# One load of four release steps in place of four loads, ahead of GpSimd's row gathers

**Trace summary.** One profiled execution on the slowest core, in us unless ns is written; L12 is line 12 of the kernel. 1 busy time (PEld: TensorE's weight loads), 2 busy tenths in 40 slices (PEclk: granted clock), 3 DMA queues, 4 the chain that ended last, 5 costly groups with the idle time before them and its releaser, 6 DMA issues. The chain is left out here.

```text
span 1489.6 us, 30544 instructions
## 1 busy us (share of the span) xinstructions
PE 1175.3 (79%) x6192; PEld 946.9 (64%) x6193; DVE 996.3 (67%) x2854; ACT 499.2 (34%) x1969; POOL 692.2 (46%) x782
## 2 busy tenths in 40 slices
PE   4996699999999878666672799999991799999900
PEld 4664466666666656444451688888881689999800
DVE  6565388888888867665674588899965234444378
ACT  2453233333333322221121655555521123333301
POOL 1001765666666566666621457676753011111175
PEclk9898599999999998787795799999995799999955
DMA  6062678888888777676757534334413972222155
GB/s 194 30 109 78 142 238 247 238 240 249 249 253 246 234 221 224 207 213 197 222 149 218 195 125 135 127 134 139 143 53 129 343 257 70 70 70 70 61 166 179
DMA packets 219212, 255.70 MB, mean 172 GB/s; under 512 B 57205, under 2 KB 193016, under 8 KB 215640
## 3 DMA queue, kind: packets, MB, share of 16 engines
q1 hardware_dynamic: 177464, 140.79, 30.0%
q0 software_dynamic: 30992, 103.79, 24.1%
q10 hardware_dynamic: 10640, 9.86, 2.1%
HBM read 139.69 MB, written 114.67 MB: 171 GB/s over the span
## 5 line engine op out<-in xcount | busy, mean ns | idle before, releaser
L738 POOL DMA_INDIRECT rows<-node_rows,srcT x391 | 389.0, 995 | 217.5 <-PE pO L1048 107.6
L1048 PE MATMUL pO<-rows,pw 128*128 x1184 | 337.2, 416 | 33.5 <-DVE pw L819 29.4
L835 DVE SCALAR_TENSOR_TENSOR acc<-acc,rsc,pO 128x257 f32<-128x257 f32 x592 | 281.0, 475 | 60.2 <-PE pO L1048 29.9
L1048 PEld LDWEIGHTS pO<-rows,pw 128*128 128x128 f32 x1184 | 216.5, 202 | 78.7 <-issue 51.7
L1408 PE MATMUL pW_<-W_again,aT 128*128 128x256 f32 x800 | 183.1, 383 | 0.4 <-DVE res L1476 0.4
L1408 PEld LDWEIGHTS pW_<-W_again,aT 128*128 128x128 f32 x800 | 149.8, 192 | 19.5 <-DVE res L1476 0.7
L1854 POOL DMA_DIRECT2D ys_rows<-ye x64 | 34.5, 539 | 238.0 <-DVE ye L1805 238.0
L1744 ACT ACTIVATE hT<-pHe,b 128x128 f32<-128x128 f32 x256 | 73.0, 368 | 192.8 <-PE pHe L1770 174.8
L1770 PEld LDWEIGHTS pHe<-xeT,w1e 128*128 128x128 f32 x1024 | 127.4, 196 | 13.7 <-DVE w1e L1795 10.5
L1770 PE MATMUL pHe<-xeT,w1e 128*128 128x128 f32 x1024 | 128.1, 279 | 9.9 <-DVE xeT L1788 9.9
L1779 PE MATMUL pYe<-w,hT 128*128 x512 | 122.1, 382 | 1.2 <-issue 0.6
(11 more groups left out here) (332 smaller groups left out, 1929.1 us busy)
## 6 DMA issues: line engine op xcount, KB each, us to landing
agg_rows<-acc SPq DMA_DIRECT2D x296, 256.0 KB
w<-in_ffn_w SPq DMA_DIRECT2D x32, 512.0 KB, 5.8
xe<-xs_rows ACTq DMA_DIRECT2D x64, 128.0 KB, 2.0
ys_rows<-ye POOLq DMA_DIRECT2D x64, 128.0 KB, 2.0
rows<-node_rows,srcT POOLq DMA_INDIRECT x391
node_rows<-xna SPq DMA_DIRECT2D x25, 136.0 KB, 1.8
xna<-in_x SPq DMA_DIRECT2D x5, 640.0 KB, 11.2
mix_rows<-hx SPq DMA_DIRECT2D x25, 128.0 KB
```

The source lines that it names most:

```text
L738: pool.indirect_dma_start(rows[:, k % RING, :], None, node_rows[:, :], at_row(srcT[:, k:k + 1])).then_inc(s_rows[k % len(s_rows)], 16)
L835: dve.scalar_tensor_tensor(out=acc[:, k % V3, s % HG, 0:D + 1], in0=before, scalar=rsc[:, g % V2, s:s + 1], in1=pO[n % PB][:, 0:D + 1], op ...
L1048: pe.matmul(pO[n % PB][:, 0:D + 1], pw[:, s // HG, s % HG, :], rows[:, ds(at[s % 4], 1), 0:D + 1].rearrange("p c f -> p (c f)"), start=Tru ...
```

**Timings so far.**

| what | us |
|---|---|
| median of 3 runs | 1490.54 |
| the runs | 1487.99, 1490.54, 1493.88 |
| span of the profiled execution | 1489.6 |
| PE busy | 1175.3 (79%) |
| DVE busy | 996.3 (67%) |
| ACT busy | 499.2 (34%) |
| POOL busy | 692.2 (46%) |
| DMA indirect gathers of line 738 | 389.0 busy, 217.5 idle before them |

**Task.**

```
xn = layernorm(x)
h  = einsum(xn, W)                      # 8 heads
e  = leaky_relu(a_s[:, src] + a_d[:, dst])
for each head:                          # softmax over the edges of one destination
    ex    = exp(e - segment_max(e, dst)[dst])
    alpha = ex / segment_sum(ex, dst)[dst]
    agg  += g * segment_sum(h[src] * alpha, dst)
x = x + layernorm(agg + bias + xn) @ Wo.T + bo + linear_attention_block(xn)
x = x + mixture_of_experts(layernorm(x))   # 16 experts, 2 for each row
```

**Patch.** Before each fourth gather, from the fifth on, the queue loads the values of the next four chunks by one TENSOR_LOAD with four registers as destination; the last load has three. It stands ahead of the landed wait of the first of the four. Each gather still waits for its own value.

```diff
                     for k in range(CHUNKS):
+                        if k >= FLY and k % FLY == 0:
+                            n = min(FLY, CHUNKS - k)
+                            steps = nc.values_load_multi_w_load_instructions(free_at[0:1, k:k + n], engines=(mybir.EngineType.Pool,), min_val=1, max_val=(GROUPS + AHEAD) * G + 1)[1]
                         if k >= len(s_rows):
                             landed(k - len(s_rows))
                         if k >= FLY:
-                            steps = pool.value_load(free_at[0:1, k:k + 1], min_val=1, max_val=(GROUPS + AHEAD) * G + 1)
-                            pool.wait_ge(prod.sem, steps)
+                            pool.wait_ge(prod.sem, steps[k % FLY])
                             pool.sem_inc(s_gate, 1)
                         pool.indirect_dma_start(rows[:, k % RING, :], None, node_rows[:, :], at_row(srcT[:, k:k + 1])).then_inc(s_rows[k % len(s_rows)], 16)
```

**After the run.** The edit saved 0.96% of the run time.

The changed kernel takes 1479.63 us, the median of four runs from 1476.20 to 1479.87; four runs of the kernel before on the same chip give 1490.97 (1487.99 to 1493.88). The ratio of the comparison is 0.9904, with a 95% interval of 0.9883 to 0.9924; the plain quotient of the two medians, 0.9924, is its upper end. In a later comparison, with more runs and on another chip, it was 0.9901 (0.9874 to 0.9927). The profiled execution has a span of 1477.7 us and a time of 1479.48; 1477.6 and 1478.5 were forecast. By the medians of the two comparisons the change is worth 11.3 and 15.1 us, and the rest of the document asks whether for the reasons given.

The account below looks back on a forecast made before the run. It took the gathers' rate, set by GpSimd's queue turn and slow loads, to bound their stage's end. 19.6 + 4.1 - 11.7 = 12 us off 1489.6, plus 0.9, gave 1478.5 us; forecast 1472 to 1483, range 1464 to 1499.

Parts of the forecast that it names:

- What sets the gathers' rate: GpSimd's queue turn, 1.22 us against the engine's 1.25, leaves 0.03 us margin, so slow loads open gaps between gathers.
- Loads and checks: On GpSimd's queue: 97 loads for 387, four registers taking 0.34 us at best, 0.48 mean; all 387 checks stay, in fours.
- rival A: Nothing to be measured, chance 0.22: bursts of load and checks take the gain back; 1483 to 1498 us, say 1490.
- The queue's turn: Four gathers cost GpSimd's queue 4.1 us against 5.0 us of engine, so on average the queue no longer limits.
- Gaps behind a long load: Idle time before gathers from 442.5 us: 19.6 us behind long loads alone goes, plus 4.1, half of mixed gaps.
- The burst: Load and four checks before every fourth gather cost 0.23 us on each of 51 bursts, 11.7 us lost.
- Landings: Gaps of 16.4 us before gathers whose earlier gather had not landed: no gain counted, as the transfers set them.
- Sum of the gaps: Gaps before the gathers from 442.5 us: 19.6 + 4.1 - 11.7 gives 12 us gain at the last gather.
- The place: Load and four checks moved ahead of the first gather's landed wait; a burst is just hidden with a 3.3 us landing.
- From the last gather to the end: Last gather near 743 us, last score matmul near 752; what follows the stage moves earlier as a whole.
- B: Slower, chance 0.12: the queue can hold no gather ready, so each burst stands open, 1.2 us over; 1508.5 us.
- C: More gain, chance 0.13: one check per load, or landings mostly as quick as 2.8 us; 24 us gain, 1466.5 us.

Follow-up runs that it names:

- e1: Kernel before with the release steps written as constants for these inputs, no loads or checks of them on GpSimd's queue, every wait kept: 1469.35 us, 0.9856.
- e8: Kernel before with a second load and second check of the same value for each gather, the wait being on the second: 1655.31 us, 1.1104.
- e2: Kernel before with each gather's single load and check moved ahead of its landed wait, still 387 loads: 1478.40 us, 0.9925.
- e3: Changed kernel with its load of four and four checks moved behind the landed wait of the first gather of four: 1495.56 us, 1.0034.
- e6: Changed kernel with each value's two-sided check replaced by a mask at its wait: 1469.09 us, 0.9859.
- e10: Kernel before with six gathers in flight in place of four and a shared semaphore, nothing else: 1472.11 us, 0.9875.
- e5: The changed kernel itself, measured again beside later ones on another chip: 1475.84 us, 0.9901.
- e4: Kernel before with an unused second load per gather, which was dropped on the way to the chip; in effect a repeat: 1491.05 us, 0.9999.

**Why the prediction was right, point by point.**

- **What sets the gathers' rate.** Held in part. That the queue's turn can set it is shown from both sides: 0.70 us in e1, 1.93 in e8, with 1.37 between. But the mean turn alone does not decide: e2 is faster than before at 1.41, e3 slower at 1.03. What counts is also how much of the turn lies behind the landed wait. The labels "PE pO" were indeed the queue's.
- **Loads and checks.** 97 loads, best 321 ns and mean 462, for 340 and 480 taken; 387 checks in fours, as taken. Of the two prices for four registers, the row of PE's queue held. The Trainium skill's figure of about 200 ns per register, in "Runtime: NRT & Kernel Launch", section "Instruction fetch mechanics", does not describe this load of four; the loads of two (502) and of three (below) are nearer to it. The page speaks of registers loaded from HBM, while `free_at` lies in SBUF, so the case is not quite the page's. The prediction's 4 us of gain by that figure does not fit its own rival A either, where 0.4 us of a longer burst is covered: by that, 0.32 us more would cost nothing.
- **The queue's turn.** Forecast 4.1 us for four, measured 1.04 x 4 = 4.2.
- **Gaps behind a long load.** 19.6 us went, as forecast. Of the 8.1 with both causes half was to go; in the tally all went, and such gaps now count as landings, which rose by 2.1. By gathers, the three of four without a burst went from 36.3 us to 18.9, -17.4, where three quarters of the forecast's 23.7 are 17.8. So this term held, though its split is no closer than what two profiles of the same kernel differ by (8.1 and 15.5 in that column).
- **The burst.** The 0.27 us on each of 51 (13.6 us) beside the forecast 0.23 (11.7) is not the same quantity: it holds all that makes these gathers late. The forecast for them was the 11.3 us of before, less a quarter of 23.7, plus 11.7: 17.1 us; they have 13.7. So the burst added some 8 us (13.7 less 5.4), and the term was 3 us too large, within what two profiles of one kernel differ by. The mechanism held: bursts stand hidden where landings are early, and without the four checks (e6) 6.4 us of these gathers' excess goes.
- **Landings.** Nothing was counted, and in the changed kernel they stayed, 24.5 us before and 20.2 after over all gaps with a landed wait (18.5 of them on the gathers without a burst). "The transfers set them" was too strong: e2 leaves 5.6 us of them by moving the load alone, and e10 leaves 1.8 by waiting for an older gather.
- **Sum of the gaps.** 47.5 to 32.5 us, -15.0, with 2.0 more of the gathers' own time: 13.0 us less from 442 us on, where 12 stood; the 3 us that the gaps gave more are those of the burst.
- **The place.** This is the step that was thin. "Moved: the load and all four checks now stand before the landed wait" entered the sum only through the lead that the queue can have. The runs show it to be at least half the matter: the same burst behind the landed wait makes its gather late by 0.65 us in place of 0.27 and makes the kernel slower than before (e3), and the place alone brings 0.75% (e2). The number was right since the forecast modelled the kernel as it is, burst ahead of the wait; who asked it "which of the two edits brings the gain" would have got the wrong answer.
- **From the last gather to the end.** The last gather came at 737.4 us, for 743 forecast, and the last score matmul at 748.6 for 752. These dates hold another 2.4 us: the first gather began at 146.9 in place of 149.3 (profiles of other kernels with the same code ahead of it range from 146.4 to 149.7, so it is scatter, not the change), and 1.8 us until 442 us. Then it is given back: -17.2 us at the last gather, -15.3 at the last score matmul, -14.4 at the first transfer of the next stage (798.4 to 784.0), -14.1 at the experts' first product (1157.6 to 1143.5), -11.8 at their last (1407.6 to 1395.8), -11.9 at the end. The forecast let the stage's gain pass whole. So its 12 us at the end were met in part because an earlier start and a small loss behind the stage cancelled; why the experts' stage took 2.3 us longer stays open. It is no property of the change: in e5, the same kernel again, the last gather comes 16.2 us earlier than before and the end 16.6, with nothing given back; and e4, in effect the kernel before, ends 6.7 us later than it though its last gather is only 1.2 later. With the medians, 11.3 and 15.1 us in two comparisons, the term itself is right within some 3 us.

**The rivals.** A, bursts that take back all: refuted for this kernel, where the gathers with a burst have 13.7 us of excess in all, and 11.3 before; e3 is what it looks like when it comes true. B, no lead at all: refuted by the timeline at 604.3 to 607.55, where a whole burst is hidden. Its mechanism, an open burst, is e3's, but at 0.65 us in all on each of 51 and not at 1.2, since, it seems, the queue has some lead there too whenever landings are early. C, one check or quick landings: four checks stayed and landings did not quicken; e6 shows its first half, and 1469.1 us stands near its 1466.5. That the wide load is split into single ones: refuted, 97 loads.

**What to carry to other kernels.**

On a sequencer that feeds an engine just in time, put loads and checks ahead of the wait that it will stand at anyway, and do that before making them fewer: batching behind that wait lumps the cost where nothing hides it (e3 against e2). Where two things can be late, count each gap against both; removing one leaves the other's gaps standing, and may let them grow (1.0% and 1.25% alone, 2.6% together). And take the number in flight as the first size to try: it cost one shared semaphore here.

**What the runs showed of the hardware.**

- A load into registers on GpSimd's queue has no steady price per value. At best: one 283 ns, two 502, three 734, four 321; sixteen on ScalarE's queue 1014, about three times four. Three values are the last load of the changed kernel (732 to 737 ns in the five other runs that have it), here with its checks, at 731 to 733.5 us:

```profile
L734 POOLq FUSED_REGOPS  x3: 147/147/147, 732.3 to 732.8; - x3
L734 POOLq SEQ_ASSERT  x3: 18/18/18, 732.5 to 733.0; - x3
L734 POOLq TENSOR_LOAD <-free_at x1: 734/734/734, 731.6 to 731.6; - x1
```

  The second and the third value cost 219 and 232 ns more, four together cost little more than one; it looks as though values were fetched singly or in fours. That is read from the durations, not tried by itself.
- A bounds check is 147 + 18 ns of instructions, and with its steps between 0.23 us of queue: four of them weigh more than the load of four. A mask is 32 ns.
